# A four-layer attention and expert kernel: all 93 matmuls on a constant that nobody reads are taken out

### What does this kernel compute?

```python
x = x + L0_xattn(_layernorm(x), ctx, ctx, mask)      # 16 heads of 8
x = x + L0_ffn(_layernorm(x))                        # 8 experts, top-k tokens for each
x = x + L1_xattn(_layernorm(x), ctx, ctx, key_mask)  # 16 heads of 8
x = x + L1_ffn(_layernorm(x))     # 8 experts: w_e * ((silu(x@W1a+b1a) * (x@W1b+b1b)) @ W2 + b2)
x = x + L2_xattn(_layernorm(x), ctx)                 # 16 heads of 64
x = x + L2_ffn(_layernorm(x))     # 8 experts: w_e * (gelu(x@w1+b1) @ w2 + b2)
x = x + L3_xattn(_layernorm(x), ctx, ctx, bias)      # 16 heads of 8
x = x + L3_ffn(_layernorm(x))     # base + the adapter whose reconstruction loss is smallest
```

### What does the change do?

The function `keep_warm` and its calls are removed, with the argument of `Norm.tensor` that asked for it. 71 of the 93 matmuls have 512 columns and 22 have 256. Nothing is put in their place.

```diff
-def keep_warm(core, pe, bank, count, columns=512):
-    for _ in range(count):
-        pe.matmul(bank[:, 0:columns], core.identb[:, :], over(core.identb[:, :], columns // P), start=True, stop=True)
...
-    def tensor(self, pe, warm=None):
-        c, s = self.core, self.s
-        if warm is not None:
-            keep_warm(c, pe, *warm)
+    def tensor(self, pe):
+        c, s = self.core, self.s
...
# NarrowAttention.tensor, heads 3 to 5 of three attentions
-                    keep_warm(c, pe, Dk[1], 2, S)
# NarrowAttention.tensor, ahead of the output
-        keep_warm(c, pe, Bk[0], 3)
# the first feed-forward block, tensor_choose
-        keep_warm(c, pe, c.ps[7], 5)
# the wide attention, heads 2 and 3
-            if 2 <= j < L:
-                keep_warm(c, pe, Bk[1], 2, S)
# the last feed-forward block, behind the loss
-        keep_warm(c, pe, c.ps[2], 6)
...
-                n1.tensor(pe, (c.ps[7], 9))
+                n1.tensor(pe)
-                n2.tensor(pe, (c.ps[7], 4))
+                n2.tensor(pe)
-                n3.tensor(pe, (c.ps[7], 8))
+                n3.tensor(pe)
-                n4.tensor(pe, (c.ps[7], 5))
+                n4.tensor(pe)
-                n5.tensor(pe, (c.ps[4], 8))
+                n5.tensor(pe)
-                n6.tensor(pe, (c.ps[7], 9))
+                n6.tensor(pe)
-                n7.tensor(pe, (c.ps[7], 8))
+                n7.tensor(pe)
```

### Where does the old version spend its time?

One profiled execution on the slowest core, in us unless ns is written; L12 is line 12 of the kernel. 1 busy time (PEld: TensorE's weight loads), 2 busy tenths in 40 slices (PEclk: granted clock), 3 DMA queues, 4 the chain that ended last, 5 costly groups with the idle time before them and its releaser, 6 DMA issues.

```text
span 413.8 us, 6191 instructions; the slowest of 8 cores (405.5 to 413.8 us)
## 1 busy us (share of the span) xinstructions
PE 350.7 (85%) x2291; PEld 215.4 (52%) x2308; DVE 234.5 (57%) x569; ACT 196.1 (47%) x373; POOL 93.1 (23%) x93
## 2 busy tenths in 40 slices
PE   2738999879778997899987999999749987899885
PEld 0413554326323333789954666666548952455463
DVE  6788731683588514565447455654481136985244
ACT  1346774482258953543344344344244424666432
POOL 8950000020200008900030364554270000000000
PEclk9978999999979998999998699999988997999999
DMA  8699910007880051000094000000400000000000
GB/s 127 176 263 282 344 59 2 0 13 167 217 255 0 2 120 33 3 1 2 0 274 133 0 2 0 2 1 2 155 30 2 2 0 0 2 0 2 2 0 14
DMA packets 8642, 27.78 MB, mean 67 GB/s; under 512 B 1594, under 2 KB 3811, under 8 KB 7940
## 3 DMA queue, kind: packets, MB, share of 16 engines
q1 hardware_dynamic: 8034, 26.01, 22.6%
q10 hardware_dynamic: 578, 1.37, 1.4%
HBM read 25.92 MB, written 1.44 MB: 66 GB/s over the span
## 4 chain that ended last, share of the span: by engine, by line
PE 51%; issue 18%; DVE 17%; ACT 7%; DMA 4%; POOL 1%; SPq 0%; POOLq 0%; DVEq 0%; ACTq 0%
PE ps L732 10%; PE ps L1114 7%; PE ps L747 6%; PE ps L1146 4%; DVE mx L549 3%; PE ps L416 3%; PE ps L469 3%; DMA rows<-in_rows 2%; PE ps L447 2%; DVE xn L161 2%; PE ps L1092 2%; ACT pbuf L520 2%; DVE junk L546 1%; PE ps L446 1%; DMA ks<-k_slots 1%
## 5 line engine op out<-in xcount | busy, mean ns | idle before, releaser
L732 PE MATMUL ps<-xnT,weights_a 128*128 128x256 f32 x192 | 48.1, 403 | 8.0 <-ACT pbuf L770 5.3
L520 ACT ACTIVATE pbuf<-ps 128x512 f32<-128x512 f32 x80 | 44.3, 595 | 17.4 <-PE ps L447 16.5
L167 POOL TENSOR_TENSOR norm_st<-norm_st,half 128x2 f32<-128x2 f32 x8 | 5.6, 696 | 196.4 <-DVE norm_st L150 196.4
L416 PE MATMUL ps<-ks,qs 128*128 128x512 bf16 x85 | 32.9, 424 | 14.9 <-issue 6.7
L732 PEld LDWEIGHTS ps<-xnT,weights_a 128*128 128x128 f32 x192 | 37.5, 202 | 13.8 <-issue 7.3
L447 PE MATMUL ps<-qs,ks 128*128 128x256 bf16 x192 | 38.0, 273 | 0.6 <-ACT pbuf L520 0.5
L1192 ACT ACTIVATE pbuf<-ps 128x512 f32<-128x512 f32 x32 | 19.1, 597 | 38.0 <-PE ps L1114 38.0
L1114 PE MATMUL ps<-weights_b,ks 128*128 128x256 f32 (+1 forms) x128 | 33.0, 404 | 0.0
L1229 DVE TENSOR_REDUCE mx<-ps 128x1 f32<-128x512 f32 x32 | 20.6, 685 | 17.1 <-PE ps L1092 10.3
L469 PE MATMUL ps<-pbuf,vs 128*9 128x256 f32 x384 | 28.7, 381 | 0.0
L1114 PEld LDWEIGHTS ps<-weights_b,ks 128*128 128x128 f32 (+1 forms) x128 | 25.6, 203 | 5.8 <-issue 0.7
(11 more groups left out here) (257 smaller groups left out, 645.8 us busy)
## 6 DMA issues: line engine op xcount, KB each, us to landing
weights_a<-in_ffn_w SPq DMA_DIRECT2D x8, 512.0 KB, 12.8
weights_a<-in_ffn_w SPq DMA_DIRECT2D x2, 2048.0 KB, 13.6
ks<-k_slots SPq DMA_DIRECT2D x9, 384.0 KB, 7.1
wide<-in_wide_w SPq DMA_DIRECT2D x1, 2048.0 KB, 25.4
weights_b<-in_ffn_w SPq DMA_DIRECT2D x4, 512.0 KB, 26.9
weights_a<-in_ffn_w1a SPq DMA_DIRECT2D x4, 512.0 KB, 9.3
weights_a<-in_ffn_w1b SPq DMA_DIRECT2D x4, 512.0 KB, 10.5
k_slots<-kparts SPq DMA_DIRECT2D x9, 128.0 KB, 3.4
```

Of the source, the lines that this page charges most:

```text
L416: pe.matmul(A[q][:, :], c.qs[:, j, q * P:q * P + P], c.ks[:, j, :], start=True, stop=True).then_inc(s["s1"].sem, 1)
L520: act.activation(c.pT[g % 2][:, h % GROUP, 2 * hf:2 * hf + 2, :], scores, ACT.Exp).then_inc(s["exped"].sem, 1)
L732: ins = pe.matmul(c.ps[i % 4][:, g * S:g * S + S], w[:, e, f * P:f * P + P], c.xnT[:, :], start=True, stop=True)
```

### How fast was the old version?

| | |
|---|---|
| time, median of 3 | 416.21 us (416.06 to 417.08) |
| span of the profiled execution, core 4 | 413.8 us (cores: 405.5 to 413.8) |
| mean granted TensorE clock, by core | 0.950 to 0.979 |
| PE busy | 350.7 us, 85% |
| DVE busy | 234.5 us, 57% |
| ACT busy | 196.1 us, 47% |
| chain that ended last | PE 51%, issue 18%, DVE 17%, ACT 7%, DMA 4% |

### What did the forecast say?

Short VectorE, ScalarE and GpSimd chains bound the kernel where fillers stand, TensorE the stretches behind them; four cold stretches of 2.0 us less a 2.0 us gain add 6 us, so 422.0 us, range 415.0 to 430.0.

### Faster or slower?

The kernel now needs 3.1% more time.

The kernel without the fillers takes 427.81 us (median, 427.36 to 429.01) where the kernel before took 416.13 us in the same comparison: a ratio of 1.0307, 95% interval 1.0277 to 1.0337, so 11.7 us slower.

A forecast was written before the change was run, and what follows sets the result against it.

The forecast's parts named there:

- the 2.0 us taken off as a gain: Three fillers ahead of each narrow attention's output, 0.65 us each time, on the chain that sets the end: at most 2 us back.
- the score phases of the attentions: Near 35, 120 and 350 us, said to be paced by VectorE's maxima: nothing counted for them.
- the list of new cold stretches: About four low-clock stretches at 2.0 us each: near 75 to 80, 296, 397 and 408 us.
- The price at the end: Last stage, at 397 and 408 us: two new cold stretches, each costing its full 2.0 us.
- The price at the first choice of experts: After the first normalization and its gate, 75 to 80 us: one new cold stretch costing 2.0 us.
- The third expert block: After the normalization ahead of this block, at 296 us: one new cold stretch costing 2.0 us.
- The strongest way to the other side: Clock falls only where it fell before, leaving only the gain: 414.5 us; faster by over 0.3% was given 0.13.

### Why was the prediction right in its direction and half too small?

The forecast was 422.0 us, 5.8 us slower than before; the change cost 11.7 us. The cause was the one named: without the fillers TensorE's granted clock falls from 1.00 to 0.50, 2.4 to 1.2 GHz, in the short waits of the normalizations and choices, and real matmuls behind them take up to nearly twice as long. On the mean of the eight cores, the last feed-forward block grew by 4.6 us, the wide attention by 3.1 and the first expert block by 2.2. Three runs show the cause. With 17 fillers put back at the end of the kernel the last block went from 23.5 to 18.9 us and the time to 423.5 us. With 23 put back in the first attention, at the normalization behind it and in the choice of experts, the first expert block went from 35.1 to 32.9 us and the time to 425.9 us. With all 93 fillers in place but only 8 columns wide the kernel took 429.3 us, as slow as without any, at a mean granted clock by core of 0.900 to 0.919 (0.892 to 0.915 without any, 0.950 to 0.979 before).

Three steps of the sum failed: the 2.0 us taken off as a gain were nothing; the score phases of the attentions, counted at nothing, cost the slowest core 2.4 us in the first attention; and the list of new cold stretches (stretches at the low clock), four at 2.0 us each, left out the wide attention and the second expert block.

The price at the end: two cold stretches of 2.0 us each were expected in the last block. It grew by 4.6 us on the mean core. The first twelve f32 matmuls went from 3.0 to 5.5 us and the final sixteen from 2.02 to 3.75. Right in both places, and 0.6 us short.

The price at the first choice of experts: 2.0 us was expected, 2.2 us measured on the mean core, and with the fillers of that part put back the stage was at 32.9 us again on all cores. Right.

The third expert block: 2.0 us was expected behind its normalization. Its first eight matmuls did slow from 1.99 to 3.78 us, but the stage grew by only 0.3 us on the mean core. The kernel before had a low-clock stretch in this stage too, on every core, and on the profiled cores TensorE waits in mid-block for ScalarE's output in both kernels, 5.34 us before and 4.20 us after; that the wait took up a part is a reading of this, not tested. Mis-sized on the mean core. On the slowest core it held: the stage went from 41.0 to 42.9 us. In all five other kernels without working fillers ahead of this block the slowest core took 43.3 to 43.9 us here, while no core was above 41.4 us in the two kernels that had them.

The gain: up to 2.0 us was taken off for the three fillers ahead of each narrow attention's output, since the chain of waits listed them. It was zero, and this step failed. From the last transposition of the values to the transposition of the output it is 1.11 or 1.12 us in both kernels, on all eight cores and in all three narrow attentions. Before, on TensorE:

```profile
69.64 0.44 PE L492 MATMUL ps<-ident,turn 128*128 128x128 f32 x2 [0.51 <-ACT turn L504]
69.92 0.81 PE L97 MATMUL ps<-identb 128*128 128x512 bf16 x3
70.75 0.53 PE L479 MATMUL ps<-ident,turn 128*128 128x128 f32 x2
```

After:

```profile
72.63 0.44 PE L481 MATMUL ps<-ident,turn 128*128 128x128 f32 x2 [0.51 <-ACT turn L493]
73.75 0.52 PE L468 MATMUL ps<-ident,turn 128*128 128x128 f32 x2 [0.68 <-DVE turn L571]
```

With the fillers gone the gap shows its true releaser, VectorE's multiplication. The fillers had ended at 70.73 us, just ahead of the transposition at 70.75, and so the chain of before went through them. At the normalizations it is the same: from GpSimd's power operation to TensorE's transposition the distance is equal within 0.01 us before and after on all cores at six of the seven that had fillers; at the one behind the first expert block it varies from core to core in both kernels (2.75 us at least in each).

The score phases of the attentions were counted at nothing, being paced by VectorE. That failed in the first attention: on three of the eight cores the clock was low from 37 to 44 us, over value matmuls and second scores (TensorE was busy 6.59 us of these 7 on one of them), and the stage took 70.9 to 71.3 us where the mean before was 68.5. Those three were among the slowest four of all, and the slowest core is the one that is timed. With the fillers put back there, no core was above 69.0 us.

The wide attention was missing from the list altogether, and on the mean core it is the largest miss, 3.1 us. The list of new cold stretches was drawn up from the trace of one core, the slowest, and that core had lost its clock in the wide attention already (83.9 us for the stage). Core 6 had too, the other six had 78.9 to 80.5 us. Without fillers all eight take 81.7 to 84.0 us. The second expert block was left out for the same reason: the cold stretch that was read there stood on three of the eight cores (56.2 us for the stage, 54.2 on the other five), and without fillers seven of eight took 55.5 to 57.5 us, 1.0 us more in the mean.

The wide attention on core 0 before, by stretches: length, then busy us and instructions of PE, PEld, DVE, ACT and POOL, then the granted clock, then the DMA share and GB/s:

```profile
231.00:234.00 3.00, 3.00 (x21) 2.09 (x20) 2.11 (x4) 1.98 (x5) 1.27 (x1) 1.00 0.00 0
234.00:237.00 3.00, 3.00 (x18) 2.18 (x18) 2.04 (x4) 1.77 (x4) 2.16 (x3) 1.00 0.00 0
```

and after:

```profile
231.00:234.00 3.00, 3.00 (x8) 2.07 (x7) 1.52 (x4) 0.60 (x1) 0.00 (x0) 0.50 0.00 0
234.00:237.00 3.00, 3.00 (x14) 1.62 (x14) 1.14 (x2) 1.34 (x3) 1.88 (x2) 0.50 0.00 0
```

TensorE is busy throughout in both and does 22 matmuls in place of 39. The two streams are not at quite the same point there, but the same work is slower: the first eight f32 score matmuls of the stage take 3.71 us (from 230.62 us) where they took 1.95 (from 230.03 us). With only the nine fillers of this stage taken out of the kernel before, the stage went to 83.0 us in the mean and the time up by a ratio of 1.0059. With only these nine put into the kernel without fillers, nothing was gained: 428.0 us, and five of eight cores at 83.9 us. Why the stage stays at 80.6 us or less on six cores of the kernel before and on three of the kernel with the nine alone was not settled; two cores with the same stream and distances, 1.6 us apart in time, fell on either side.

Slowest core against slowest core, which is what the metric compares, the 12.3 us between the two profiled cores are spread otherwise than on the mean core: the last block 4.8, the first attention 2.4, the first expert block 2.0, the third 1.9, the second 1.3, the last attention 0.7, the second attention 0.6 and the start 0.6 us, less 2.1 us in the wide attention, which was at the low clock for 10.2 us on the slowest core before (83.9 us) and took 81.7 after. So the four stretches of the forecast are 8.7 us there and were sized well, and what it missed is the gain that did not come and a net 3.6 us of stages that it did not list.

The low clock itself cost less than its length. From the mean granted clock of the cores (0.964 and 0.906) and their mean spans, twice the missing share gives 30 us at the low level before and 79 us after, per core, an estimate (on four cores after it counts in 3.5 us at 0.81 too); the some 50 us more cost 12.5. The Trainium skill, page "TensorE: Matmul & The Clock Gate", section "Terms", puts the penalty at the throttled time times the missing share of the clock, which would be about 25 us by this estimate; here the measurement is half of that. TensorE was idle for part of the low-clock time, 16 of the 79 us on the mean core after and 6 of the 30 before; for the rest the likely reason, not tested by itself, is that VectorE and ScalarE pace many of the matmuls under it. The same page says in its section "Part 1: The HAM clock gate" that "the default state is throttled, and activity releases the throttle"; the run with 8-column fillers agrees: with all 93 instructions, but little for each to do, the mean granted clock stayed at 0.900 to 0.919 and the time at 429.3 us.

The strongest way to the other side, that the gaps are short enough for the clock to fall only where it did before, did not happen: the choice of experts and the last block fell to 0.50 on every core, where before no core had been below 1.00 but for at most the last 0.3 us.

### What carries over to other kernels?

Matmuls that nobody reads can hold TensorE's clock over a wait of a few microseconds: here they filled 21.5 us in which the engine had mostly nothing else to do, did not delay the transpositions behind them at six normalizations and three attention outputs, and were worth 11.7 us. Price their removal, or their use, stage by stage and on all cores, not on the slowest one alone: a cold stretch that the slowest core already has is one that the others have yet to lose. Low-clock time counts mostly where TensorE sets the pace behind the wait, and where a filler shows on the chain of waits, look at what released the instruction behind it before calling it a cost.

### What did the runs show of the hardware that was not expected?

The clock of a stage can differ between cores of one execution that run the same stream: in the wide attention with nine fillers the granted clock between 221 and 224 us was 1.00 on one core and 0.54 on another that was 1.6 us ahead of it, worth 5.0 us in that stage (78.9 against 83.9). Both had held 1.00 for over 45 us, and the distances between TensorE's instructions were the same until the fall. The clock also fell where TensorE was far from idle: it was busy 1.81 us of the 3 around the fall on that core. Fillers of 8 columns took 166 ns each in the median where those of 512 columns took 379 ns, and did nothing for the clock.
